# Scan: the changes of a chunk made by GpSimd from rows that DMAs spread over all partitions, and a border that scales two columns first

## What was changed

Chunks 0 and 1 keep their matmuls. For chunks 2 to 15 the Gram rows, and the Gram rows times the mean column, go to DRAM once; from there two DMAs a chunk bring them to all 128 partitions (two times 512 KB), three chunks deep. GpSimd multiplies them by v and adds the mean part, in eight operations a chunk over steps 1 to 8 of the chunk before. VectorE reads changes from SBUF. At the border GpSimd scales the first two columns ahead and the rest later; VectorE does the guard scan first, then both columns in one addition, and waits for the rest only ahead of `others`.

```diff
+        PRODUCT_CHUNKS, SPREADS = 2, 3
+                spread=sb("spread", [128, SPREADS, 2, STEPS, 2 * ROWS]),
+        g.mean_gram = g.t1[:, :].rearrange("p (n r) -> p n r", r=2 * ROWS)
+        gram_rows = nc.dram_tensor("gram_rows", (2, NCH // TILE_CHUNKS, 128, 2 * ROWS), F32, kind="Internal").ap()
-        PIECE_AT = (10, 12, 14)
+        PIECE_AT, LATE_AT = (9, 11, 13), (3, 7)
         def changes(i):
             c, o = divmod(i, STEPS)
+            if c >= PRODUCT_CHUNKS:
+                return g.spread[:, c % SPREADS, 0, o, :].rearrange("p (t k) -> p t k", k=2)
...
                 if rescale:
                     w_row = g.w_rows[:, 2 * STEPS, :]
                     w = w_row[:, 1:2]
-                    dve.wait_ge(wf_done, c)
-                    dve.wait_ge(yscaled, 2 * c)
...
+                if i % STEPS == 0 and before >= PRODUCT_CHUNKS:
+                    dve.wait_ge(change_done, 4 * (before - PRODUCT_CHUNKS + 1))
+                ahead = 2 if o == STEPS - 1 and c + 1 < NCH else 1
+                def next_columns():
+                    if t + 2 < end:
+                        first = g.fac[:, t + 2:t + 2 + ahead, ANSWERS]
+                        stt(first, changes(i)[:, at + 1:at + 1 + ahead, :], w, first, ALU.mult, ALU.add).then_inc(first_done, 1)
                 def others():
+                    if rescale:
+                        dve.wait_ge(yscaled, 2 * c)
...
+                if rescale:
+                    guard()
+                    dve.wait_ge(wf_done, c)
+                    dve.wait_ge(yscaled, 2 * c - 1)
+                    dve.wait_ge(rest_done, t - 1)
+                    next_columns()
+                else:
+                    wait(dve, rest_done, min(t - 1, SEQ - 3))
+                    next_columns()
+                    guard()
...
-                if c < NCH - 1 and o in PIECE_AT:
+                if c + 1 < PRODUCT_CHUNKS and o in PIECE_AT:
                     piece(c + 1, PIECE_AT.index(o))
...
+            def change_rows(c, part, second):
+                n, steps = 4 * (c - PRODUCT_CHUNKS) + part, slice(4 * part, 4 * part + 4)
+                first = 2 * (4 * part + 3)
+                made = g.spread[:, c % SPREADS, 0, steps, first:]
+                if second:
+                    pool.wait_ge(change_made, n + 1)
+                    pool.tensor_tensor(made, made, g.spread[:, c % SPREADS, 1, steps, first:], ALU.add).then_inc(change_done, 1)
+                else:
+                    if part == 0:
+                        pool.wait_ge(spread_in[c % SPREADS], 32 * ((c - PRODUCT_CHUNKS) // SPREADS + 1))
+                    v_of = g.vT[:, STEPS * c + 4 * part:STEPS * c + 4 * part + 4]
+                    pool.tensor_tensor(made, made, v_of.unsqueeze(2).to_broadcast([128, 4, 2 * ROWS - first]), ALU.mult).then_inc(change_made, 1)
...
-                    scale_answers(c, 1, 2)
+                    scale_answers(c, 1, 3)
...
-                    scale_answers(c, 2, STEPS)
-                if c % TILE_CHUNKS < 2 and c - c % TILE_CHUNKS + TILE_CHUNKS < NCH and o in (1, 5, 7, 9):
-                    mask_rows(c // TILE_CHUNKS + 1, 4 * (c % TILE_CHUNKS) + (1, 5, 7, 9).index(o))
+                    scale_answers(c, 3, STEPS)
+                if PRODUCT_CHUNKS <= c + 1 < NCH and 1 <= o <= 8:
+                    change_rows(c + 1, (o - 1) // 2, (o - 1) % 2)
...
+                for c in range(PRODUCT_CHUNKS, NCH):
+                    rows, n = rows_of(c)
+                    if c - SPREADS >= PRODUCT_CHUNKS:
+                        sp.wait_ge(first_done, STEPS * (c - SPREADS + 1))
+                        sp.wait_ge(rest_done, STEPS * (c - SPREADS + 1))
+                    for part in range(2):
+                        source = gram_rows[part, n, rows.start + STEPS * part:rows.start + STEPS * (part + 1), :].rearrange("i r -> (i r)")
+                        sp.dma_start(g.spread[:, c % SPREADS, part, :, :].rearrange("p i r -> p (i r)"),
+                                     source.unsqueeze(0).to_broadcast([128, 2 * STEPS * ROWS])).then_inc(spread_in[c % SPREADS], 16)
```

More of the change, by code:

```diff
@@ L231, in build @@
         g = type("Buffers", (), buffers)
-        g.masked = v[:, 0, 1:5, :].rearrange("p w n -> p (w n)")[:, 0:4 * STEPS * ROWS].rearrange("p (a i r) -> p a i r", a=2, i=STEPS)
+        g.masked = v[:, 0, 1:5, :].rearrange("p w n -> p (w n)")[:, 0:2 * STEPS * ROWS].rearrange("p (i r) -> p i r", i=STEPS)
+        g.mean_gram = g.t1[:, :].rearrange("p (n r) -> p n r", r=2 * ROWS)
+        gram_rows = nc.dram_tensor("gram_rows", (2, NCH // TILE_CHUNKS, 128, 2 * ROWS), F32, kind="Internal").ap()
         g.t5, g.t6, g.t7, g.t8, g.t9 = g.vsq, g.msq, g.mlog, g.mem_T, g.yn
@@ L243, in build @@
             sem("f_done"), sem("wf_done"), sem("row_made"), sem("yscaled"), sem("er_done"), sem("m_done"), sem("yi_added"))
+        gram_out, mean_gram_done, change_made, change_done = sem("gram_out"), sem("mean_gram_done"), sem("change_made"), sem("change_done")
+        spread_in = [sem("spread_in0"), sem("spread_in1"), sem("spread_in2")]
         prod_pool, start_pool, own_done = sem("prod_pool"), sem("start_pool"), sem("own_done")
@@ L573, in scan_dve @@
                     w = w_row[:, 1:2]
-                    dve.wait_ge(wf_done, c)
-                    dve.wait_ge(yscaled, 2 * c)
                 at = t + 1 - STEPS * before
                 end = min(STEPS * (before + 2), SEQ + 1)
-                if i % (STEPS // 2) == 0:
+                if i % (STEPS // 2) == 0 and before < PRODUCT_CHUNKS:
                     dve.wait_ge(z_full, 2 * i // STEPS + 1)
[L581 to L584, removed]
+                if i % STEPS == 0 and before >= PRODUCT_CHUNKS:
+                    dve.wait_ge(change_done, 4 * (before - PRODUCT_CHUNKS + 1))
@@ L586, in others @@
+                ahead = 2 if o == STEPS - 1 and c + 1 < NCH else 1
[3 more added lines that the diff above has]
+                        stt(first, changes(i)[:, at + 1:at + 1 + ahead, :], w, first, ALU.mult, ALU.add).then_inc(first_done, 1)
                 def others():
+                    if rescale:
+                        dve.wait_ge(yscaled, 2 * c)
                     if t + 3 < end:
-                        rest = g.fac[:, t + 3:end, ANSWERS]
@@ L589, in others @@
[L589 to L596, removed]
+                        rest = g.fac[:, t + 2 + ahead:end, ANSWERS]
@@ new lines, in others, with guard @@
+                        stt(rest, changes(i)[:, at + 1 + ahead:at + end - t - 1, :], w, rest, ALU.mult, ALU.add).then_inc(rest_done, 1)
+                def guard():
+                    dve.wait_ge(scanned, t)
+                    if o == 0:
+                        dve.wait_ge(bound_scaled, c)
+                    dve.tensor_tensor_scan(now[:, Q_KEPT - 1:Q_KEPT + 1], now[:, MINUS_2P:MINUS_2P + 1].to_broadcast([128, 2]),
+                                           now[:, LEAST_AT:Q_AT + 1:Q_AT - LEAST_AT], g.carry[:, t, BOUND_AT:BOUND_AT + 1], ALU.mult, ALU.max)\
+                        .then_inc(root_and_q, 1)
@@ L633, in piece @@
                 if n == 0:
-                    pe.wait_ge(masked_done, 4 if c == 0 else 8 * (at + 1))
+                    pe.wait_ge(masked_done, 4 if c == 0 else 8)
                     wait(pe, rest_done, STEPS * (c - 1))
@@ L641, in piece @@
                 z = z_banks[c % 2][step // (STEPS // 2)][:, place:place + 2 * ROWS * steps].rearrange("p (i t) -> p i t", i=steps)
-                last = pe.matmul(z[:, :, first:], g.va_rows[rows, at, :], g.masked[rows, at % 2, step:step + steps, first:],
+                last = pe.matmul(z[:, :, first:], g.va_rows[rows, at, :], g.masked[rows, step:step + steps, first:],
                                  start=True, stop=True)
@@ L680, in scan_pe @@
                     piece(0, 3 + o // 2)
-                if c < NCH - 1 and o in PIECE_AT:
+                if c + 1 < PRODUCT_CHUNKS and o in PIECE_AT:
                     piece(c + 1, PIECE_AT.index(o))
-                if 1 <= c < NCH and o in (0, 8):
-                    piece(c, 3 + o // 8)
+                if 1 <= c < PRODUCT_CHUNKS and o in LATE_AT:
+                    piece(c, 3 + LATE_AT.index(o))
             turn_weights, change_memory, _ = fold(NCH)
@@ L748, in scan_pool, with mask_rows @@
             pool.tensor_tensor(skip[:, :], skip[:, :], x[:, :], ALU.add).then_inc(skip_added, 1)
-            def mask_rows(n, part):
+            def mask_rows(part):
                 steps = slice(2 * part, 2 * part + 2)
-                pool.tensor_tensor(g.masked[:, n % 2, steps, :], g.gram[:, n, :].unsqueeze(1).to_broadcast([128, 2, 2 * ROWS]),
+                pool.tensor_tensor(g.masked[:, steps, :], g.gram[:, 0, :].unsqueeze(1).to_broadcast([128, 2, 2 * ROWS]),
                                    own[:, steps].unsqueeze(2).to_broadcast([128, 2, 2 * ROWS]), ALU.mult).then_inc(masked_done, 1)
@@ L758, in scan_pool @@
             for part in range(4):
-                mask_rows(0, part)
```

(16 more changed lines are left out.)

## The program it belongs to

```python
def step(M, kv):                       # M: 64 x 128 per batch element
    k_t, v_t = kv
    v_pred = jnp.einsum('bf,bfd->bd', k_t, M)
    surprise = jnp.linalg.norm(v_t - v_pred, axis=-1, keepdims=True)
    delta = k_t[:, :, None] * v_t[:, None, :]
    M = M + eta_c[None, :, None] * surprise[:, :, None] * delta
    return (_ln2(M), None)             # layer norm over all of M
M, _ = jax.lax.scan(step, M0, (kT, vT))
mem_out = jnp.einsum('btf,bfd->btd', phi(q), M)
x = x + mem_out @ Wout.T
```

## Baseline

| | before |
|---|---|
| time, median of 3 | 819.33 us (818.94 to 833.7) |
| profiled execution | 818.51 us |
| span of the profiled core | 816.7 us (cores: 807.3 to 816.7) |
| scan, first to last sum over partitions (L676) | 282.6 to 549.4 us |
| busy over the span | PE 89%, DVE 77%, ACT 64%, POOL 41% |
| a 512 KB weight load (wqkv), issue to landing | 4.8 us |

### Its profile

How to read it: one execution, slowest core, us unless ns; L and a number is a source line. 1 busy time by engine, 2 the same in 40 slices (tenths; PEclk the granted TensorE clock), 3 DMA queues, 4 the chain that set the end, 5 groups by cost and what they waited for, 6 DMA issues and landing times.

```text
span 816.7 us, 25431 instructions; the slowest of 8 cores (807.3 to 816.7 us)
## 1 busy us (share of the span) xinstructions
PE 725.1 (89%) x9149; PEld 521.3 (64%) x9149; DVE 627.6 (77%) x2654; ACT 519.4 (64%) x1514; POOL 337.1 (41%) x617
## 2 busy tenths in 40 slices
PE   6798999999998789888899889988798999998997
PEld 2466666666667566666666666664466666666666
DVE  4577777777773699999999999994577777777773
ACT  3577777787883655554555555553487777887883
POOL 2454555445453633233233322221454555445440
PEclk9999999999999855555555555557799999999999
DMA  5835453545351000000000000000244453535220
GB/s 141 211 101 136 110 156 105 147 109 137 106 155 67 1 0 1 2 1 1 2 1 1 2 1 2 1 1 22 67 112 130 114 146 107 160 107 131 76 61 9
DMA packets 45606, 60.01 MB, mean 73 GB/s; under 512 B 9004, under 2 KB 27560, under 8 KB 45480
## 3 DMA queue, kind: packets, MB, share of 16 engines
q1 hardware_dynamic: 45480, 58.38, 26.9%
HBM read 34.26 MB, written 0.13 MB: 42 GB/s over the span
## 4 chain that ended last, share of the span: by engine, by line
DVE 35%; issue 23%; PE 22%; POOL 11%; ACT 8%; DMA 1%; SPq 0%; POOLq 0%; DVEq 0%; ACTq 0%
DVE fac L538 9%; POOL turned L1521 6%; DVE poly L534 5%; PE bank_p L981 5%; DVE res L594 4%; PE bank_t L1073 4%; DVE res L566 3%; DVE prod L1357 3%; DVE arg L611 3%; PE bank_p L996 3%; DVE poly L528 2%; POOL diff L1515 2%; PE bank_m L1085 2%; ACT L1270 1%; PE bank_t L1036 1%
## 5 line engine op out<-in xcount | busy, mean ns | idle before, releaser
L676 PE MATMUL bank_o<-terms,ones 128*128 128x28 f32 x512 | 160.4, 404 | 29.7 <-POOL terms L802 19.3
L676 PEld LDWEIGHTS bank_o<-terms,ones 128*128 128x128 f32 x512 | 128.1, 311 | 78.6 <-POOL terms L802 55.9
L1521 POOL TENSOR_TENSOR turned<-prod 128x512 f32<-128x512 f32 x96 | 120.5, 1275 | 51.7 <-DVE prod L1357 51.7
L981 PE MATMUL bank_p<-wqkv,xs 128*128 128x512 f32 x240 | 124.7, 634 | 7.1 <-DVE prod L1357 2.9
L802 POOL TENSOR_TENSOR terms<-fac 128x12 f32<-128x12 f32 x254 | 54.6, 215 | 169.6 <-DVE fac L538 168.4
L714 ACT ACTIVATE w_now<-arg 128x6 f32<-128x6 f32 x256 | 53.6, 209 | 95.5 <-DVE arg L611 94.6
L1515 POOL TENSOR_TENSOR diff<-diff,rnorm 128x512 f32<-128x512 f32 x48 | 50.0, 1042 | 126.2 <-DVE diff L1385 126.2
L1353 DVE TENSOR_TENSOR prod<-bank_p,rots 128x512 f32<-128x512 f32 x96 | 65.7, 685 | 34.5 <-ACT sq L1195 34.4
L1527 POOL TENSOR_TENSOR turned<-turned,rnorm 128x512 f32<-128x512 f32 x48 | 50.0, 1042 | 72.9 <-ACT rnorm L1203 69.5
L981 PEld LDWEIGHTS bank_p<-wqkv,xs 128*128 128x128 f32 x240 | 43.2, 197 | 53.9 <-issue 29.9
L708 ACT ACTIVATE res<-res 128x1 f32<-128x1 f32 x256 | 52.3, 204 | 39.0 <-DVE res L566 9.6
(11 more groups left out here) (232 smaller groups left out, 1520.0 us busy)
## 6 DMA issues: line engine op xcount, KB each, us to landing
v<-v_rows SPq DMA_DIRECT2D x360, 65.0 KB
wqkv<-in_w_qkv SPq DMA_DIRECT2D x36, 512.0 KB, 4.8
wo<-in_w_o SPq DMA_DIRECT2D x12, 512.0 KB, 5.4
w<-in_w SPq DMA_DIRECT2D x12, 341.0 KB
scale_in<-in_scales SPq DMA_DIRECT2D x12, 128.0 KB, 3.4
w<-in_w SPq DMA_DIRECT2D x12, 128.0 KB
const<-in_consts SPq DMA_DIRECT2D x2, 256.0 KB, 8.5
w<-in_w SPq DMA_DIRECT2D x12, 42.5 KB
```

Source lines behind the costliest of these rows:

```text
L676: pe.matmul(bank_o[t % 2][:, 0:ROW], g.ones[:, :], g.terms[:, t, :], start=True, stop=True).then_inc(coef_full, 1)
L981: pe.matmul(fill_bank[i][:, :], xs[:, HALF * j:HALF * j + HALF], wqkv[:, p, at:at + GROUP], start=True, stop=True).then_inc(proj_full, 1)
L1521: pool.tensor_tensor(turned[:, n, :], prod[:, n % 2, 0, :], prod[:, n % 2, 1, :], ALU.add).then_inc(turned_done, 1)
```

## Expected

The prediction took the scan's 256 dependent steps, paced by VectorE, to bound the kernel. It summed 819.3 - 6.7 (border) - 4.2 (products) + 0.5 (scaling at the start) to about 809 us, range 802 to 815 in 8 of 10 cases.

## Measured

New time over old: 1.016, so slower.

The changed kernel takes 833.4 us (median of 5, 831.38 to 846.87) against 819.33 us before; the ratio is 1.016, with a 95% interval of 1.0126 to 1.0195. It is slower by 1.6%, where about 809 us had been forecast, 802 to 815 us as the range.

A forecast was written before the change was run, and what follows sets the result against it.

The forecast's parts named there:

- a shorter border: At 15 chunk borders, guard scan first and two columns scaled ahead: 1.45 us falls to about 1.0 us, 6.7 us saved.
- products gone from TensorE's order: Change-row products no longer stand ahead of sums the next step needs: 0.3 us in each of 14 chunks, 4.2 us saved.
- GpSimd's new work off the path: Eight added GpSimd operations a chunk, at most 232 columns, estimated 0.6 us or less each, fit a step beside the terms.
- DMAs that fit: Two 512 KB transfers per chunk, at 4.8 us as for a weight load, fit 16.7 us on DMA engines idle before.
- The rival way: GpSimd's new work delays VectorE on the same memory, 0.2 us at 112 steps, 22 us, 831 us; no separate chance given.
- VectorE now reads changes from SBUF, which I count as nothing.: In the scan, VectorE's reading of changes from SBUF was claimed to cost nothing.
- 0.5 us at the start: One scaling of the grams at the kernel's start may cost 0.5 us.

## Looking back

### Why the prediction was wrong

The forecast was about 809 us, from four steps: a shorter border, products gone from TensorE's order, GpSimd's new work off the path, DMAs that fit. The kernel took 833.4 us against 819.33 us (ratio 1.016, 1.0126 to 1.0195). The main cause is one, and the runs show it: GpSimd's new operations read SBUF, and each VectorE operation that takes both of its inputs from SBUF and starts beside one is held nearly until that one ends. With these 112 operations left out, and all else of the change kept, the kernel took 807.58 us (ratio to before 0.9884); its scan was 24.2 us shorter than the change's, 0.22 us for each operation on average.

- **The step that failed: "after its 0.2 us for the terms it fits a step, and so stays off the path".** GpSimd's operations did fit the step, at 0.42 to 0.69 us each, and nothing waited for them by a semaphore. But fitting into an idle engine's time isn't being off the path when the work's reads hold the other engine. VectorE's product of two columns took 0.65 us instead of 0.15 us beside a GpSimd addition of 0.69 us. With the operations replaced by memsets of 0.57 us, as long but without reads, the kernel took 808.31 us: it is GpSimd's reads, and neither its writes nor its order. The Trainium skill, SBUF — State Buffer, section Who interferes with whom, says just that: a VectorE instruction with two SBUF inputs contends with a GpSimd instruction that reads SBUF, and not with one that only writes it. The traces agree with both halves (the product of two columns took 0.65 us beside GpSimd's addition and 0.15 us beside a memset at the same place).
- **The rival way had been named with its size: 0.2 us at each of 112 steps, 22 us, 831 us.** It had no chance of its own: 831 us lies outside the range of 802 to 815 us, to which 8 in 10 were given, and inside "within 2%" of 819.33 us. Its cause was right; that its 0.2 us, for which it named no row, came so near to the measured 0.22 us is luck, since the single operations were held by 0.07 to 0.50 us. The weighing was at fault, not the list. The trace of before had the evidence: at the start of the scan a VectorE product of two columns lasts 0.75 us beside a GpSimd multiplication of 0.84 us. Between 284 and 445 us of that trace GpSimd also multiplied Gram rows by masks, 24 times for 0.41 us, and hardly harmed VectorE: beside 22 of these it started operations that read PSUM, and they kept their length. Beside one it started `arg`, the scan that sets a weight, with both inputs in SBUF, and that lasted 0.40 us instead of 0.22 us.
- **"VectorE now reads changes from SBUF, which I count as nothing."** Taken alone that holds: without GpSimd beside it the addition of 56 columns takes 0.269 us from SBUF and 0.265 us from PSUM. But it made one more kind of operation open to the hold: beside the same GpSimd multiplication it took 0.27 us from PSUM and 0.49 us from SBUF. In one chunk of the changed kernel five of the eight held operations are such additions, 0.7 us of the 1.9 us of all eight; the other three had both inputs in SBUF before the change as well.
- **The DMAs were forecast as free, and they are.** Each transfer of 512 KB landed in 4.9 us (median), by a forecast of 4.8 us. With the spreading DMAs of 3 of 14 chunks alone the kernel took 833.17 us, its scan 282.9 us, as with all (833.4 us, 282.8 us).
- **Border and products, 6.7 and 4.2 us, less 0.5 us at the start, were near as a sum, but the two savings hang together.** The changed kernel without GpSimd's operations gained 9.5 us (ratio 0.9884; 7.8 to 11.0 us) of the 10.4 us, 8.1 us of it in the scan; the scan began no later (279.2 us before, 278.8 us after), so no 0.5 us shows at the start. But the kernel before with the new border alone gained only 1.7 us (815.2 us, ratio 0.9979, 0.9962 to 0.9996): the border step fell from 1.45 to 1.05 us, and the next rose from 1.04 to some 1.36 us, since TensorE's sum came late behind a product. Take away one wait, and the next sits 0.3 us behind it. With the products gone too, that step was back at 1.06 us, and the two steps behind a product fell by 0.13 and 0.10 us, 0.23 us a chunk where 0.3 us had been forecast. The multiplications by masks left GpSimd's order together with the products, but they had held hardly anything. What the products would gain without the new border, no run says.

### What to carry to other kernels

Before work is moved to an idle GpSimd beside a VectorE chain of tiny operations, count the VectorE operations whose inputs both lie in SBUF: each that starts beside a GpSimd operation that reads SBUF can be held for nearly all that is left of it, and no wait shows it; it shows as a duration, a 0.15 us operation that lasts 0.65 us and ends with GpSimd's. One input in PSUM, or a GpSimd operation that only writes, is free of it. Look for such stretched durations in the trace of before, where GpSimd already runs, and read the saving of one wait together with what comes next behind it.

### What the runs showed of the hardware that had not been expected

- The hold was already to be seen before the change. Timeline of the kernel before, ahead of the first step of its scan and beside a mask:

```profile
281.49 0.84 POOL L764 TENSOR_TENSOR terms<-fac,z 128x254 f32<-128x254 f32 x1
281.59 0.75 DVE L528 TENSOR_TENSOR poly<-res,carry 128x2 f32<-128x2 f32 x1
...
435.83 0.40 POOL L753 TENSOR_TENSOR v<-gram,own 128x128 f32<-128x128 f32 x1
435.85 0.40 DVE L611 TENSOR_TENSOR_SCAN arg<-res,carry 128x2 f32<-128x2 f32 x1
```

- A short GpSimd operation costs nothing. `terms` (12 columns, 0.21 us) runs in every step beside VectorE's `poly` and `arg`, and they keep their 0.15 and 0.22 us. Whether it holds nothing, or only for so short a time that it doesn't show, the trace leaves open: `poly` starts before it, and `arg` by its own length ends 0.10 us behind it. In the changed kernel:

```profile
389.18 0.15 DVE L536 TENSOR_TENSOR poly<-res,carry 128x2 f32<-128x2 f32 x1
389.21 0.21 POOL L843 TENSOR_TENSOR terms<-fac 128x12 f32<-128x12 f32 x1 [0.28 <-DVE fac L546]
389.30 0.22 DVE L635 TENSOR_TENSOR_SCAN arg<-res,carry 128x2 f32<-128x2 f32 x1
```

- The hold grows with GpSimd's columns. Beside the additions of 232, 200 and 168 columns in one chunk (0.69, 0.62, 0.55 us) the VectorE operation that starts 0.06 us later gets 0.50, 0.36 and 0.36 us longer. Each time it ends 0.02 us after GpSimd's, though it needs 0.15 or 0.22 us by itself.
